# Expert layer of a vision tower: the down product with the intermediate values as PE's loaded operand

## The chip, the core and the metric

One program on one core of a Trainium2 chip. The metric is the device time of one launch in microseconds (us). PE is TensorE, PEld its weight loads, DVE VectorE, ACT ScalarE, POOL GpSimd, SP the engine that issues most of the DMAs. A matmul on PE loads one operand into the array (128 rows by up to 128 columns) and streams the other one past it. All data are float32.

## What is computed

A two-layer tower on 16 images of 56 x 56 tokens and a class token, 64 wide. Only its mixture of experts matters here. Each token goes to one of 8 experts, which takes at most C = 7843 tokens into `buf`; then two products with a width of F = 256 between them:

```python
hmid = jax.nn.relu(jnp.einsum('ecd,edf->ecf', buf, w1) + b1[:, None, :])
ybuf = jnp.einsum('ecf,efd->ecd', hmid, w2) + b2[:, None, :]
```

## The kernel before

The program runs five stages one after the other, with all engines meeting between them: window attention (A), a gated memory (B), routing and experts (R), an image recurrence (D) and slice attention (E). The names of tiles in the profile begin with the stage's letter. The change is in R alone.

R first works out each token's slot, and POOL scatters the tokens' rows into `xb` in HBM (8 experts of 7936 rows, 64 wide). Then the experts run in S = 64 steps, 8 to an expert. A step takes 1024 rows (the last of an expert 768) as a block of 128 partitions by 512 (384) columns, so that a partition holds 8 (6) rows of 64 values. `wide(n)` is that column count. One step, in the order of its data:

- SP fetches the block from `xb` into `xs` (L1174), up to four blocks ahead.
- turn-in (`turn_in`, L1208): PE transposes it, 128 columns at a time, so that the 64 values of a row lie on partitions, for two halves b of the rows at once; DVE copies the result from PSUM bank `px` to `xt` (L1353).
- up (L1220): w1 is loaded, 64 rows by 128 columns, and `xt` streamed, 512 columns; 4 matmuls, for two halves f of the 256 intermediate values and the two b.
- relu with b1: ACT for b = 0 (L1283), DVE for b = 1 (L1369), from PSUM into `hm`, which has the intermediate values on partitions. `hm` takes the tiles `nth` and `run` in turn, and those are its names in the profile.
- down (`down`, L1232): w2 is loaded, 128 rows by 64 columns, and `hm` streamed, 512 columns; 4 matmuls into bank `pd`, where the 64 results of a row lie on partitions.
- ACT adds b2, one value per partition, and copies to `yt` (L1287, in the profile R_cum).
- turn-out (`turn_out`, L1241): PE transposes back, so that rows lie on partitions; DVE copies to `ys` (`leave`, L1359).
- SP stores `ys` to `yb` (L1184). Stage D gathers from `yb` on POOL (L1491).

Each engine's order is written out by hand, with waits on semaphores. On PE an iteration n is up(n), turn-in(n+1), turn-out(n-1), down(n). On DVE it is the two relus of n, the copy of n+1, leave(n-1). SP's is fetch(n+3), then the wait for leave(n) and the store of n. All weights of the stage come as one tile, `pack_x` (L1166).

Of the kernel before, what the change touches and what calls it, by code (L numbers as in the profile page):

```python
# [6 lines left out]
ALU = mybir.AluOpType  # L7
ACT = mybir.ActivationFunctionType
AX = mybir.AxisListType

B, D, SIDE = 16, 64, 56
# [11 lines left out]
E, F = 8, 256  # L23
# [17 lines left out]
    "e": (("sel", 128), ("wxt", SH * (D + 1)), ("wsl", G), ("unit", D + 1), ("bsl", SH * G), ("temp", SH),  # L41
          ("wfa", SH * (D + 1)), ("wqt", 2 * D), ("wvt", 2 * D), ("wkt", D), ("wout", SH * D)),
    "f": (("ident", 128), ("bo", 1)),
    "x": (("w1", E * F), ("w2", 2 * E * D), ("b1", 2 * E), ("b2t", E), ("ident", 128)),
}


# [60 lines left out]
def bc(ap, shape):  # L108
    return ap.to_broadcast(shape)
# [987 lines left out]
def routing_and_experts(nc, a, lg, y2, xb, yb, gidx, keepp):  # L1097
    with ExitStack() as ctx:
        m = Mem(nc, ctx, "R")
# [6 lines left out]
        L, eq, X, oh, cum, nth, run = (m.sb(n, [128, N, E]) for n in ("L", "eq", "X", "oh", "cum", "nth", "run"))  # L1106
# [7 lines left out]
        w1 = part["w1"].rearrange("p (e f) -> p e f", e=E)  # L1114
        w2 = part["w2"].rearrange("p (e h d) -> p e h d", e=E, h=2)
        b1, b2, ident = part["b1"].rearrange("p (e h) -> p e h", h=2), part["b2t"], part["ident"]
        ps = m.ps("ps", [128, 4096])
        steps = [(e, r, min(2 * BLK, CAPP - r)) for e in range(E) for r in range(0, CAPP, 2 * BLK)]
        S, LX, LY = len(steps), 4, 3
# [8 lines left out]
        scattered, w_in = m.sems("scattered w_in")  # L1128
        x_in = m.sems(" ".join(f"x_in{u}" for u in range(LX)))
        y_out = m.sems(" ".join(f"y_out{u}" for u in range(LY)))  # L1130
        xt_done, xtc_done, up_done, relu_a, relu_v, down_done, ytc_done, yt_done, ys_done = m.sems(
            "xt_done xtc_done up_done relu_a relu_v down_done ytc_done yt_done ys_done")
        m.open()
        flat = lambda t: t[:].rearrange("p n e -> p (n e)")
        spare = lambda t, k: flat(t)[:, BLK * k:BLK * k + BLK]
        hm = [flat(t)[:, 0:4 * BLK].rearrange("p (b f t) -> p b f t", b=2, f=2) for t in (nth, run)]
        xs, xt = [spare(X, k) for k in range(LX)], [spare(X, LX + k) for k in range(2)]
        yt, ys = [spare(cum, k) for k in range(2)], [spare(cum, 2 + k) for k in range(LY)]
        bank = lambda k: ps[:, BLK * k:BLK * k + BLK]
        px, pd, py = bank(0), bank(1), bank(2)  # L1140
        ph = [[bank(3 + 2 * b + f) for f in range(2)] for b in range(2)]

        def wide(n):
            return steps[n][2] // 2
# [5 lines left out]
        with nc.Block() as block:  # L1150
# [38 lines left out]
            @block.tensor  # L1189
            def _(pe):  # L1190
                pe.wait_ge(loads_in, 80)
                pe.wait_ge(ready, 1)
                pe.wait_ge(oh_done, 1)
                for j, n in cuts:
                    nc.tensor.matmul(ps[:, j:j + n], later[:], flat(oh)[:, j:j + n], start=True, stop=True).then_inc(after_done, 1)
                for k, (j, n) in enumerate(cuts):
                    pe.wait_ge(cum_done, k + 1)
                    nc.tensor.matmul(ps[:, j:j + n], ones[:], flat(oh)[:, j:j + n], start=True, stop=True).then_inc(tot_done, 1)
                mm, turn = nc.tensor.matmul, nc.tensor.transpose
                pe.wait_ge(totc_done, len(cuts))  # L1200
                pe.wait_ge(w_in, 16)

                def turn_in(n):
                    pe.wait_ge(x_in[n % LX], 16 * (n // LX + 1))
                    if n >= 1:
                        pe.wait_ge(xtc_done, n)
                    for j in range(0, wide(n), 128):
                        last = turn(px[:, j:j + 128], xs[n % LX][:, j:j + 128], ident)  # L1208
                    last.then_inc(xt_done, 1)

                def up(n):
                    e, k = steps[n][0], wide(n)
                    pe.wait_ge(xtc_done, n + 1)
                    for f in range(2):
                        if n >= 1:
                            pe.wait_ge(relu_a, 2 * n - 1 + f)
                            pe.wait_ge(relu_v, 2 * n - 1 + f)
                        for b in range(2):
                            s = slice(64 * b, 64 * b + 64)
                            last = mm(ph[b][f][:, 0:k], w1[s, e, 128 * f:128 * f + 128], xt[n % 2][s, 0:k],  # L1220
                                      start=True, stop=True)
                        last.then_inc(up_done, 1)

                def down(n):
                    e, k = steps[n][0], wide(n)
                    if n >= 1:
                        pe.wait_ge(ytc_done, n)
                    for f in range(2):
                        pe.wait_ge(relu_a, 2 * n + 1 + f)
                        pe.wait_ge(relu_v, 2 * n + 1 + f)  # L1230
                        for b in range(2):
                            last = mm(pd[64 * b:64 * b + 64, 0:k], w2[:, e, f], hm[n % 2][:, b, f, 0:k],  # L1232
                                      start=f == 0, stop=f == 1, skip_group_check=True)
                    last.then_inc(down_done, 1)

                def turn_out(n):
                    pe.wait_ge(ytc_done, n + 1)
                    if n >= 1:
                        pe.wait_ge(ys_done, n)
                    for j in range(0, wide(n), 128):  # L1240
                        last = turn(py[:, j:j + 128], yt[n % 2][:, j:j + 128], ident)  # L1241
                    last.then_inc(yt_done, 1)

                turn_in(0)
                for n in range(S + 1):
                    if n < S:
                        up(n)
                    if n + 1 < S:
                        turn_in(n + 1)
                    if n >= 1:  # L1250
                        turn_out(n - 1)
                    if n < S:
                        down(n)

            @block.scalar
            def _(act):
                A = nc.scalar.activation
                for dst, src in ((upto, "c_upto"), (ones, "c_ones"), (real, "c_real"), (slot, "c_slot")):
                    act.dma_start(dst[:], a[src]).then_inc(loads_in, 16)

                def totals(k):
                    j, n = cuts[k]
                    c = slice(4 * k, 4 * k + n // (B * E))
                    act.wait_ge(tot_done, k + 1)
                    A(tot[:, :, :, c], ps[:, j:j + n].rearrange("p (c b e) -> p e b c", b=B, e=E), ACT.Copy).then_inc(totc_done, 1)

                for k, (j, n) in enumerate(cuts):
                    act.wait_ge(after_done, k + 1)
                    A(flat(cum)[:, j:j + n], ps[:, j:j + n], ACT.Copy).then_inc(cum_done, 1)
                    if k:  # L1270
                        totals(k - 1)
                totals(len(cuts) - 1)
                act.wait_ge(sub_done, 1)
                A(flat(X), flat(X), ACT.Exp).then_inc(exp_done, 1)
                act.wait_ge(w_in, 16)
                act.wait_ge(prb_done, 1)
                for n in range(S):
                    e, k = steps[n][0], wide(n)
                    for f in range(2):
                        act.wait_ge(up_done, 2 * n + f + 1)  # L1280
                        if n >= 2:
                            act.wait_ge(down_done, n - 1)
                        A(hm[n % 2][:, 0, f, 0:k], ph[0][f][:, 0:k], ACT.Relu, bias=b1[:, e, f:f + 1]).then_inc(relu_a, 1)  # L1283
                    act.wait_ge(down_done, n + 1)
                    if n >= 2:
                        act.wait_ge(yt_done, n - 1)
                    A(yt[n % 2][:, 0:k], pd[:, 0:k], ACT.Identity, bias=b2[:, e:e + 1]).then_inc(ytc_done, 1)  # L1287

            @block.vector
            def _(dve):  # L1290
                V = nc.vector
# [61 lines left out]
                    V.tensor_copy(xt[n % 2][:, 0:wide(n)], px[:, 0:wide(n)]).then_inc(xtc_done, 1)  # L1353

                def leave(n):
                    dve.wait_ge(yt_done, n + 1)
                    if n >= LY:
                        dve.wait_ge(y_out[n % LY], 16 * (n // LY))
                    V.tensor_copy(ys[n % LY][:, 0:wide(n)], py[:, 0:wide(n)]).then_inc(ys_done, 1)  # L1359

                turned(0)
                for n in range(S + 1):
                    if n < S:
                        e, k = steps[n][0], wide(n)
# [896 lines left out]
def packed(a, c):  # L2261
# [4 lines left out]
    def twice(v):  # L2266
        return np.concatenate([v.reshape(D, -1)] * 2, 0)
# [24 lines left out]
    for j, n in enumerate("ifo"):  # L2292
# [23 lines left out]
    g["pack_f"] = join("f", {"ident": c["c_ident"], "bo": twice(a["s_b_out"])})  # L2316
    px = {"w1": np.tile(a["e_w1"].transpose(1, 0, 2).reshape(D, -1), (2, 1)),
          "w2": a["e_w2"].reshape(E, 2, 128, D).transpose(2, 0, 1, 3), "b1": a["e_b1"].reshape(E, 2, 128).transpose(2, 0, 1),
          "b2t": twice(np.ascontiguousarray(a["e_b2"].T)), "ident": c["c_ident"]}
    g["pack_x"] = join("x", px)  # L2320
    g["xw"] = a["xw"]
    for name in ("c_upto", "c_ones", "c_real", "c_slot"):
# [48 lines left out]
```

## Time and profile before

| | us |
|---|---|
| median of 3 runs | 4077.23 (4071.42 to 4077.73) |
| profiled execution | 4100.62 |
| its span in the trace | 4098.8 |
| busy PE / PEld | 3110.8 / 1792.4 |
| busy DVE / ACT / POOL | 2513.4 / 2134.2 / 2577.7 |

The busy times are sums over five stages with different limits, so the share that an engine has of the whole span says little about one of them. What bounds the stage of the change is read from the stretch that it takes, some 2163 to 2468 us from the span's start. A row of the timeline gives the start, the time from there to the end of the last instruction merged into it, the engine, line, operation, tiles (out<-in) and the count. A matmul's time has the array's latency in it, so rows of matmuls overlap, and how long a block holds PE is read from start to start. A float32 matmul appears as two products, each with a weight load; a transpose as one. The shape of a PE row is loaded rows * loaded columns, then rows x streamed columns. PEclk is TensorE's granted clock as a share of 2.4 GHz, so 0.50 is 1.2 GHz.

### The profile page before, as it was taken

To read this page: it belongs to the slowest core of one execution; us is meant where nothing else is said; L and a number is where in the kernel's file an instruction comes from. 1 tells how busy PE (TensorE), PEld (TensorE's weight loads), DVE (VectorE), ACT (ScalarE), POOL (GpSimd) and SP (SyncE) were. 2 spreads that over 40 slices of the span, in tenths; PEclk is the share of its full clock that TensorE was granted. 3 is DMA by queue.
4 is the path that set the end of the run, shared out by engine and by line. 5 is a ranking of instruction groups with operands and counts; after the bars stand their busy time and mean duration, and the time that the engine had idled before them with its cause. 6 is when DMAs were issued, how large, how long until landed. Compare 5 with 4: busy or idle time off the path is not lost. (4 is left out here: it accounts for less than half of the span.)

```text
span 4098.8 us, 68523 instructions
## 1 busy us (share of the span) xinstructions
PE 3110.8 (76%) x25536; PEld 1792.4 (44%) x25536; DVE 2513.4 (61%) x3049; ACT 2134.2 (52%) x3049; POOL 2577.7 (63%) x1541
## 2 busy tenths in 40 slices
PE   8999998799999993000008995777767999999997
PEld 6777776355555552000003442333323455555555
DVE  7888888688888885100004552444437777777872
ACT  5666665677777772000003444778754555455542
POOL 7777775488877880677770006777717666667661
PEclk9999999899999996555559997899879999999997
DMA  1111110122222211111102332455420122112211
GB/s 42 38 42 38 38 42 31 62 75 88 72 73 77 66 46 67 56 42 41 41 15 96 110 107 80 127 127 133 123 94 22 44 58 56 54 54 62 56 52 43
DMA packets 245667, 265.62 MB, mean 65 GB/s; under 512 B 81320, under 2 KB 163788, under 8 KB 245149
## 3 DMA queue, kind: packets, MB, share of 16 engines
q1 hardware_dynamic: 211102, 226.95, 17.6%
q0 software_dynamic: 25600, 21.10, 3.0%
q10 hardware_dynamic: 8640, 13.19, 0.9%
q8 instruction: 210, 3.44, 0.4%
q14 instruction: 115, 0.94, 0.1%
HBM read 127.14 MB, written 139.15 MB: 65 GB/s over the span
## 5 line engine op out<-in xcount | busy, mean ns | idle before, releaser
L1491 POOL DMA_INDIRECT D_row<-yb,D_idx x400 | 389.0, 973 | 438.8 <-DMA D_prob<-keepp 317.2
L2148 POOL TENSOR_TENSOR E_w<-E_w,E_rs 128x1024 f32<-128x1024 f32 x200 | 380.4, 1902 | 313.0 <-DVE E_rs L2071 313.0
L1382 POOL DMA_INDIRECT xb<-R_row,R_si x400 | 388.9, 972 | 213.0 <-issue 121.5
L181 POOL TENSOR_TENSOR A_kmask<-A_ksb,A_pack_a 128x3584 f32<-128x3584 f32 x56 | 356.4, 6364 | 152.6 <-ACT A_ksb L328 152.6
L1208 PE MATMUL R_ps<-R_pack_x,R_X 128*128 128x128 f32 x248 | 42.0, 292 | 538.3 <-DMA R_X<-xb 538.3
L1353 DVE COPY R_X<-R_ps 128x512 f32<-128x512 f32 x64 | 42.6, 665 | 509.8 <-PE R_ps L1208 509.8
L1283 ACT ACTIVATE R_nth<-R_ps,R_pack_x 128x512 f32<-128x512 f32 x64 | 44.0, 688 | 557.6 <-PE R_ps L1220 557.6
L2142 POOL TENSOR_TENSOR E_hs<-E_w 128x512 f32<-128x512 f32 x200 | 254.7, 1273 | 85.6 <-ACT E_w L2021 85.6
L1208 PEld LDWEIGHTS R_ps<-R_pack_x,R_X 128*128 128x128 f32 x248 | 26.5, 143 | 585.4 <-issue 585.4
L2021 ACT ACTIVATE E_w<-E_w 128x1024 f32<-128x1024 f32 x200 | 211.4, 1057 | 135.2 <-DVE E_w L2063 132.8
L2055 DVE TENSOR_REDUCE E_mx<-E_lg 128x16 f32<-128x1024 f32 x200 | 237.3, 1187 | 68.3 <-PE E_lg L1860 67.7
L1860 PE MATMUL E_lg<-E_wxs,E_ya 64*128 64x512 f32 x800 | 241.6, 678 | 34.2 <-DVE E_w L2063 32.1
L410 DVE COPY A_vbd<-A_v 128x512 f32<-128x512 f32 x392 | 248.7, 680 | 15.3 <-PE A_v L268 15.2
L2063 DVE TENSOR_TENSOR E_w<-E_lg,E_mx 128x1024 f32<-128x1024 f32 x200 | 243.2, 1216 | 1.4
L2017 ACT ACTIVATE E_ob<-E_o 128x128 f32<-128x128 f32 (+1 forms) x187 | 51.9, 278 | 326.1 <-PE E_o L1902 305.3
L1895 PEld LDWEIGHTS E_o<-E_wts,E_mo 128*64 128x64 f32 x2992 | 166.5, 143 | 122.3 <-issue 113.2
L1895 PE MATMUL E_o<-E_wts,E_mo 128*64 128x128 f32 (+1 forms) x2992 | 212.3, 287 | 2.3 <-ACT E_ob L2017 2.2
L2027 ACT ACTIVATE E_wts<-E_wt 128x512 f32<-128x512 f32 (+1 forms) x400 | 210.2, 577 | 0.4 <-PE E_wt L1881 0.3
L268 PE MATMUL A_v<-A_pack_a,A_vm 128*128 128x128 f32 x1568 | 203.5, 275 | 5.9 <-DVE A_vbd L410 4.4
L1872 PE MATMUL E_z<-E_w,E_yk 128*64 128x512 f32 (+1 forms) x800 | 208.0, 598 | 0.0
L1881 PE MATMUL E_wt<-E_pack_f,E_w 128*128 128x128 f32 (+1 forms) x1600 | 207.8, 273 | 0.0
L268 PEld LDWEIGHTS A_v<-A_pack_a,A_vm 128*128 128x128 f32 x1568 | 178.3, 141 | 63.8 <-issue 52.2
(302 smaller groups left out, 8266.1 us busy)
## 6 DMA issues: line engine op xcount, KB each, us to landing
xb<-B_blank SPq DMA_DIRECT2D x62, 256.0 KB, 4.0
R_X<-xb SPq DMA_DIRECT2D x56, 256.0 KB, 2.9
yb<-R_cum SPq DMA_DIRECT2D x56, 256.0 KB, 2.0
B_x<-h SPq DMA_DIRECT2D x25, 512.0 KB, 4.4
h<-B_hh SPq DMA_DIRECT2D x25, 512.0 KB, 3.7
y<-B_yt SPq DMA_DIRECT2D x25, 512.0 KB, 2.6
R_row<-y SPq DMA_DIRECT2D x25, 512.0 KB, 3.3
A_xg<-in_xw SPq DMA_DIRECT2D x56, 224.0 KB
```

The source lines that it names most:

```text
L181: nc.gpsimd.tensor_tensor(kmask[i % 2][:], bc(ksb[i % 2][:].unsqueeze(2), [128, J, H, Q]), bc(head_of_row[:].unsqueeze(1).unsqueeze(3), [1 ...
L268: last = turn(V3[n % 3][:, 128 * w:128 * w + 128], vm[i % 2][:, 4 * k + w].rearrange("p h q -> p (h q)"), ident[:])
L410: V.tensor_copy(vbd[:, 4 * k:4 * k + 4], V3[n % 3][:].rearrange("p (w d) -> p w d", w=4)).then_inc(vbd_done, 1)
L1382: pool.indirect_dma_start(out=xb, out_offset=bass.IndirectOffsetOnAxis(ap=si[:, B * c + b:B * c + b + 1], axis=0), in_=row[c % U][:, D * r ...
L1491: pool.indirect_dma_start(out=row[n % LR][:, k, b], out_offset=None, in_=yb, in_offset=bass.IndirectOffsetOnAxis(ap=idx[:, c, i:i + 1], ax ...
L1860: last = mm(LG[:, BANK[b]], ya[i % 3][HALF[b], t], wxs[HALF[b], :], start=True, stop=True)
L1895: last = mm(o[HALF[b], 0:k], mo[n % 2][:, b, q], wts[:, g % KEPT, b, 128 * q:128 * q + k], start=q == 0, stop=q == SQ - 1, skip_group_chec ...
L2021: A(wf, wf, ACT.Exp).then_inc(exp_done, 1)
L2055: V.tensor_reduce(mx[g % 3][:], l3, AX.X, ALU.max).then_inc(mx_done, 1)
L2063: TT(w[:, g % SLOTS].rearrange("p b (h g) -> p (b h) g", g=G), l3, bc(mx[g % 3][:].unsqueeze(2), [128, 2 * SH, G]), ALU.subtract).then_inc ...
L2142: TT(hs[g % 2][:], w4[:, :, 0], w4[:, :, 1], ALU.add).then_inc(hs_done, 1)
L2148: TT(w3, w3, bc(rs[g % 3][:].unsqueeze(2), [128, 2 * SH, G]), ALU.mult).then_inc(w_done, 1)
```

## The change

In the down product the operands change places. PE now loads `hm`, 128 intermediate values by 128 rows, and streams the 64 columns of w2. For each 128 columns j of the block, each b and each f there is one matmul, which accumulates over f: 16 in a full step, 12 in a narrow one, where there were 4. The results have rows on partitions and go to one of two PSUM banks, `pd[n % 2]`. The turn-out, ACT's pass with b2 and the tile `yt` go away. DVE's `leave` adds b2 as it copies from PSUM, so b2 is packed as 8 x 64 values on every partition, where it was 8 per partition. On PE, down(n-1) stands where the turn-out of n-1 stood, and down(n) is gone from the end of the iteration; it waits for leave(n-2), which frees its bank.

```diff
-    "x": (("w1", E * F), ("w2", 2 * E * D), ("b1", 2 * E), ("b2t", E), ("ident", 128)),
+    "x": (("w1", E * F), ("w2", 2 * E * D), ("b1", 2 * E), ("b2t", E * D), ("ident", 128)),
...
-        px, pd, py = bank(0), bank(1), bank(2)
+        px, pd = bank(0), [bank(1), bank(2)]
...
                 def down(n):
                     e, k = steps[n][0], wide(n)
-                    if n >= 1:
-                        pe.wait_ge(ytc_done, n)
+                    if n >= 2:
+                        pe.wait_ge(ys_done, n - 1)
                     for f in range(2):
                         pe.wait_ge(relu_a, 2 * n + 1 + f)
                         pe.wait_ge(relu_v, 2 * n + 1 + f)
+                    for j in range(0, k, 128):
                         for b in range(2):
-                            last = mm(pd[64 * b:64 * b + 64, 0:k], w2[:, e, f], hm[n % 2][:, b, f, 0:k],
-                                      start=f == 0, stop=f == 1, skip_group_check=True)
+                            for f in range(2):
+                                last = mm(pd[n % 2][:, j + 64 * b:j + 64 * b + 64], hm[n % 2][:, b, f, j:j + 128], w2[:, e, f],
+                                          start=f == 0, stop=f == 1, skip_group_check=True)
                     last.then_inc(down_done, 1)
-
-                def turn_out(n):
...
                     if n >= 1:
-                        turn_out(n - 1)
-                    if n < S:
-                        down(n)
+                        down(n - 1)
...
-                    act.wait_ge(down_done, n + 1)
-                    if n >= 2:
-                        act.wait_ge(yt_done, n - 1)
-                    A(yt[n % 2][:, 0:k], pd[:, 0:k], ACT.Identity, bias=b2[:, e:e + 1]).then_inc(ytc_done, 1)
...
                 def leave(n):
-                    dve.wait_ge(yt_done, n + 1)
+                    dve.wait_ge(down_done, n + 1)
...
-                    V.tensor_copy(ys[n % LY][:, 0:wide(n)], py[:, 0:wide(n)]).then_inc(ys_done, 1)
+                    e, k = steps[n][0], wide(n)
+                    TT(ys[n % LY][:, 0:k].rearrange("p (s d) -> p s d", d=D), pd[n % 2][:, 0:k].rearrange("p (s d) -> p s d", d=D),
+                       bc(b2[:, D * e:D * e + D].unsqueeze(1), [128, k // D, D]), ALU.add).then_inc(ys_done, 1)
```

The new down product is L1234, the new leave L1348. PE's order at the start of the steps, before (L1208 turn-in, L1220 up, L1232 down, L1241 turn-out; the shape is that of the result, the count that of the matmuls as written):

```order
L1208 MATMUL R_ps<-R_pack_x,R_X 128x128 x4
L1220 MATMUL R_ps<-R_X,R_pack_x 128x512 x4
L1208 MATMUL R_ps<-R_pack_x,R_X 128x128 x4
L1232 MATMUL R_ps<-R_nth,R_pack_x 64x512 x4
L1220 MATMUL R_ps<-R_X,R_pack_x 128x512 x4
L1208 MATMUL R_ps<-R_pack_x,R_X 128x128 x4
L1241 MATMUL R_ps<-R_pack_x,R_cum 128x128 x4
L1232 MATMUL R_ps<-R_run,R_pack_x 64x512 x4
```

and now:

```order
L1208 MATMUL R_ps<-R_pack_x,R_X 128x128 x4
L1220 MATMUL R_ps<-R_X,R_pack_x 128x512 x4
L1208 MATMUL R_ps<-R_pack_x,R_X 128x128 x4
L1220 MATMUL R_ps<-R_X,R_pack_x 128x512 x4
L1208 MATMUL R_ps<-R_pack_x,R_X 128x128 x4
L1234 MATMUL R_ps<-R_pack_x,R_nth 128x64 x16
```

The first down product stood before the second up and now stands behind it and behind the third turn-in; from then on each iteration is an up, a turn-in and the down of the step before.

PE's order at the end of the steps, before:

```order
L1220 MATMUL R_ps<-R_X,R_pack_x 128x512 x4
L1208 MATMUL R_ps<-R_pack_x,R_X 128x128 x3
L1241 MATMUL R_ps<-R_pack_x,R_cum 128x128 x4
L1232 MATMUL R_ps<-R_nth,R_pack_x 64x512 x4
L1220 MATMUL R_ps<-R_X,R_pack_x 128x384 x4
L1241 MATMUL R_ps<-R_pack_x,R_cum 128x128 x4
L1232 MATMUL R_ps<-R_run,R_pack_x 64x384 x4
L1241 MATMUL R_ps<-R_pack_x,R_cum 128x128 x3
```

and now:

```order
L1220 MATMUL R_ps<-R_X,R_pack_x 128x512 x4
L1208 MATMUL R_ps<-R_pack_x,R_X 128x128 x3
L1234 MATMUL R_ps<-R_pack_x,R_run 128x64 x16
L1220 MATMUL R_ps<-R_X,R_pack_x 128x384 x4
L1234 MATMUL R_ps<-R_pack_x,R_nth 128x64 x16
L1234 MATMUL R_ps<-R_pack_x,R_run 128x64 x12
```

The last turn-out, which stood behind the last down and ACT's pass on it, is gone; the last two down products follow each other.

## Rows read from the trace of the kernel before

**Rows 1.** Windows: stretch, its us, busy us of each engine (instructions), PEclk, DMA.

```profile
2280.00:2320.00 40.00, 40.00 (x207) 17.35 (x205) 22.92 (x35) 17.75 (x27) 0.00 (x0) 1.00 0.37 115
```

**Rows 2.** Timeline of PE, one full step and the next one's start.

```profile
2300.53 0.66 PE L1208 MATMUL R_ps<-R_pack_x,R_X 128*128 128x128 f32 x4
2301.03 0.60 PE L1241 MATMUL R_ps<-R_pack_x,R_cum 128*128 128x128 f32 x4
2301.56 1.94 PE L1232 MATMUL R_ps<-R_nth,R_pack_x 128*64 128x512 f32 x8
2303.43 1.99 PE L1220 MATMUL R_ps<-R_X,R_pack_x 64*128 64x512 f32 x8
2305.34 0.66 PE L1208 MATMUL R_ps<-R_pack_x,R_X 128*128 128x128 f32 x4
```

**Rows 3.** Waits of POOL: who, for whom, us in all, times, longest.

```profile
POOL D_row L1491 <- DMA D_prob<-keepp: 317.2, 1, 317.2
```

**Rows 4.** Timeline of PE, the down product of a narrow step.

```profile
2464.61 1.51 PE L1232 MATMUL R_ps<-R_run,R_pack_x 128*64 128x384 f32 x8
```

**Rows 5.** Timeline of PE and its loads around L772, in stage B.

```profile
915.36 0.14 PEld L702 LDWEIGHTS B_PD<-B_pack_b,B_k 128*128 128x128 f32 x1
915.47 1.86 PEld L772 LDWEIGHTS B_PB<-B_pack_b,B_yy 128*128 128x128 f32 x16
...
915.57 1.86 PE L772 MATMUL B_PB<-B_pack_b,B_yy 128*128 128x16 f32 x16
917.28 0.31 PE L701 MATMUL B_PC<-B_pack_b,B_vw 128*128 128x128 f32 x1
```

**Rows 6.** Timeline of PE's loads at L734, in stage B.

```profile
1103.65 1.01 PEld L734 LDWEIGHTS B_PB<-B_wk 128*64 128x64 f32 x32 [0.81 <-issue]
```

**Rows 7.** Timeline of PE, DVE and ACT at the steps' start and end.

```profile
2169.79 2.28 PE L1232 MATMUL R_ps<-R_nth,R_pack_x 128*64 128x512 f32 x8
...
2169.90 0.69 DVE L1353 COPY R_X<-R_ps 128x512 f32<-128x512 f32 x1 [0.28 <-PE R_ps L1208]
...
2466.17 0.58 ACT L1287 ACTIVATE R_cum<-R_ps,R_pack_x 128x384 f32<-128x384 f32 x1 [1.45 <-PE R_ps L1232]
...
2467.39 0.56 DVE L1359 COPY R_cum<-R_ps 128x384 f32<-128x384 f32 x1 [1.98 <-PE R_ps L1241]
```

**Rows 8.** Timeline of DVE in a full step.

```profile
2304.60 1.61 DVE L1369 TENSOR_SCALAR R_run<-R_ps,R_pack_x 128x512 f32<-128x512 f32 x2 [2.01 <-PE R_ps L1220]
...
2306.72 0.68 DVE L1359 COPY R_cum<-R_ps 128x512 f32<-128x512 f32 x1
```

**Rows 9.** Groups of DVE by form: busy us, mean ns of one, idle before.

```profile
L1645 DVE TENSOR_TENSOR D_x<-D_pt,D_hx 128x512 f32<-128x512 f32 x48 | 33.2, 692 | 37.9 <-PE D_pt L1506 37.9
```

**Rows 10.** DMA issues: count, KB each, median us from issue to landing.

```profile
R_X<-xb SPq DMA_DIRECT2D x56, 256.0 KB, 2.9
...
R_pack_x<-in_pack_x SPq DMA_DIRECT2D x1, 1612.0 KB, 7.4
```

**Rows 11.** Timeline of SP's queue around the load of the weights' pack.

```profile
1655.19 0.43 SPq L1166 DMA_DIRECT2D R_pack_x<-in_pack_x  x1
1670.23 0.32 SPq L1157 DMA_DIRECT2D R_row<-y  x1
```

**Rows 12.** Windows (columns as in rows 1) of stage B.

```profile
1395.70:1399.10 3.40, 2.31 (x21) 2.10 (x21) 3.37 (x3) 3.02 (x5) 3.40 (x2) 1.00 0.00 0
1399.10:1402.50 3.40, 3.40 (x32) 3.40 (x32) 2.31 (x2) 1.02 (x2) 3.27 (x2) 0.50 0.58 160
```

**Rows 13.** Timeline of PE: L772 and L688 there, and L688 at 919.

```profile
1395.23 1.86 PE L772 MATMUL B_PB<-B_pack_b,B_yy 128*128 128x16 f32 x16
...
1399.10 2.08 PE L688 MATMUL B_PB<-B_q,B_k 64*128 64x128 f32 x16 [1.09 <-DVE B_lgs L1072]
1400.94 1.82 PE L688 MATMUL B_PD<-B_q,B_k 64*128 64x128 f32 x16
...
919.46 1.16 PE L688 MATMUL B_PB<-B_q,B_k 64*128 64x128 f32 x16 [1.10 <-DVE B_lgs L1072]
920.42 1.09 PE L688 MATMUL B_PD<-B_q,B_k 64*128 64x128 f32 x16
```

More of the change, by code:

```diff
@@ L1130, in routing_and_experts @@
         y_out = m.sems(" ".join(f"y_out{u}" for u in range(LY)))
-        xt_done, xtc_done, up_done, relu_a, relu_v, down_done, ytc_done, yt_done, ys_done = m.sems(
-            "xt_done xtc_done up_done relu_a relu_v down_done ytc_done yt_done ys_done")
+        xt_done, xtc_done, up_done, relu_a, relu_v, down_done, ys_done = m.sems(
+            "xt_done xtc_done up_done relu_a relu_v down_done ys_done")
         m.open()
@@ L1137, in routing_and_experts @@
         xs, xt = [spare(X, k) for k in range(LX)], [spare(X, LX + k) for k in range(2)]
-        yt, ys = [spare(cum, k) for k in range(2)], [spare(cum, 2 + k) for k in range(LY)]
+        ys = [spare(cum, k) for k in range(LY)]
         bank = lambda k: ps[:, BLK * k:BLK * k + BLK]
-        px, pd, py = bank(0), bank(1), bank(2)
+        px, pd = bank(0), [bank(1), bank(2)]
         ph = [[bank(3 + 2 * b + f) for f in range(2)] for b in range(2)]
@@ L1230, in down @@
                         pe.wait_ge(relu_v, 2 * n + 1 + f)
+                    for j in range(0, k, 128):
                         for b in range(2):
-                            last = mm(pd[64 * b:64 * b + 64, 0:k], w2[:, e, f], hm[n % 2][:, b, f, 0:k],
-                                      start=f == 0, stop=f == 1, skip_group_check=True)
+                            for f in range(2):
+                                last = mm(pd[n % 2][:, j + 64 * b:j + 64 * b + 64], hm[n % 2][:, b, f, j:j + 128], w2[:, e, f],
+                                          start=f == 0, stop=f == 1, skip_group_check=True)
                     last.then_inc(down_done, 1)
-                def turn_out(n):
[L1237 to L1242, printed above, removed]
                 turn_in(0)
@@ L2318, in packed @@
           "w2": a["e_w2"].reshape(E, 2, 128, D).transpose(2, 0, 1, 3), "b1": a["e_b1"].reshape(E, 2, 128).transpose(2, 0, 1),
-          "b2t": twice(np.ascontiguousarray(a["e_b2"].T)), "ident": c["c_ident"]}
+          "b2t": np.tile(a["e_b2"].reshape(1, -1), (128, 1)), "ident": c["c_ident"]}
     g["pack_x"] = join("x", px)
```

## Prediction

> **What bounds the kernel now.** I read the windows of the expert stage first. From 2200 to 2440 PE is busy for the whole of each of six windows (40.00 of 40.00 us) at a granted clock of 1.00, while DVE is busy for 22.92 us and ACT for 17.75 in the one that stands for them [rows 1]. So the stage lasts as long as PE's instructions stand in a row, and what another engine does matters only if it makes PE wait. Next I read the timeline of one step on PE [rows 2]. From one turn-in to the next it is 2305.34 - 2300.53 = 4.81 us: turn-in 0.50, turn-out 0.53 (2301.03 to 2301.56), down 1.87 (2301.56 to 2303.43), up 1.91. Between starts there is no gap that a releaser ended. The transposes show one product each and every other matmul two (4 as written, 8 in the row), each with its own weight load.
>
> The stage is serial with what is around it: the gathers of the next stage on POOL waited 317.2 us in all, until its first loads landed [rows 3], and these are issued after the last store. A microsecond more or less on PE is one of the kernel. There are 64 steps, 8 experts with 7 of 512 columns and one of 384.
>
> **The change, part by part.** *Removed from PE, in each full step:* the turn-out and the old down, 0.53 + 1.87 = 2.40 us [rows 2]. Transposes among themselves start 0.11 apart (0.60 less the 0.27 of one, over three), and a narrow step has one fewer, so its turn-out is 0.42; its old down is shorter by what its row is, 1.94 - 1.51 = 0.43, so 1.44 [rows 2, 4]. Together 1.86. From these two widths, 128 streamed columns cost 0.107 us (0.43 over four passes).
>
> *Added to PE:* 16 matmuls with a 128x128 weight load and 64 streamed columns each (12 in a narrow step). In the trace that is 32 loads and 32 products (24). The stage has no such row, but another stage has a close one: L772 loads 128x128 f32 values, which are an intermediate too, and streams 16 columns [rows 5]. Its 16 products stand behind transposes, as the new ones will, and from the first of them to the next matmul it is 917.28 - 915.57 = 1.71 us. The 16 loads took 1.86 us with the last one's own 0.19 in it, so (1.86 - 0.19) / 15 = 0.111 us apart. As the columns alone would take 0.013, it is the load that sets this pace. The question is whether 64 columns, 0.053 us of streaming, fit beside a load of 0.111. The nearest row is L734: 64-column loads and 64 streamed columns, two halves of the array at once. Its 16 pairs of loads took 1.01 us, 0.14 of it the last one's own, so a pair each 0.058 [rows 6]. Columns alone are 0.053 there, so the load ran beside them. I take 0.111 for every load after the sixteenth.
>
> So 32 products take 1.71 + 16 x 0.111 = 3.49 us. Behind them stands up, which uses the array in two halves of rows: between the last turn-out and the first down, which change shape as well, 0.53 - 3 x 0.11 = 0.20 goes by where it is 0.11 among transposes [rows 2], so such a change costs 0.09. But 3.49 counts to the next matmul's start, 0.11 after the last product, of which 0.05 is that product's streaming and the rest is a load that then begins later anyway: +0.06, with 0.05 either way. The new block is 3.55 us, and in a narrow step 3.55 - 8 x 0.111 = 2.66.
>
> *Sum on PE:* 3.55 - 2.40 = +1.15 us in 56 steps and 2.66 - 1.86 = +0.80 in 8: 64.4 + 6.4 = **+70.8 us**. A full step becomes 5.96 us.
>
> *The ends.* At the start, the first down moves behind the second up, and that one needs the second turned block, which DVE's copy has at 2169.90 + 0.69 = 2170.59; PE had the old down in that time from 2169.79, so it now idles 0.8. In return that down leaves the stretch of low clock, where its row is 2.28 against 1.94: -0.3 [rows 2, 7]. At the end ACT's bias pass and the last turn-out go: DVE's last pass began 2467.39 - 2466.17 = 1.2 us after ACT's, and now takes its place [rows 7]. Together -0.7.
>
> *Off the path.* ACT loses its 64 bias passes; nothing waits for ACT. DVE's copy of 0.68 becomes an add from PSUM with a bias from SBUF; a pass of that shape with two inputs, one in PSUM, takes 0.69 [rows 8, 9]. Its four passes come to some 2.9 us of 5.96. Where the cover is gone: up needs the turned block of its step, and DVE ends that 0.7 us after turn-in at the earliest, behind leave (until some 0.9 us after up's start) and two relus; the relus start 1.2 us after up does (2304.60 against 2303.43), so leave is out of their way, and the copy is done about 3.4 us into the step, 2.6 before it is due [rows 2, 8]. A leave slower by less than 2 us costs nothing.
>
> The new wait: down(n) waits on PE for ys_done of step n-2, with the next up and turn-in queued behind. That add ends about 0.9 us after down(n-2) does, some 5 us before down(n). PSUM has two banks for it. On SP the load of block n+4 is queued behind the store of block n, which now waits for the end of the later down; it is issued about 1.3 us after down(n) ends and needed 5.96 + 1.91 after it. That leaves 6.5 us for a landing of 2.9 [rows 10]. The weights' pack grows by 504 columns, 252 KB on 1612; it landed 7.4 us after 1655.19, and the next thing on SP went out at 1670.23, so 1.2 us more lie in that slack [rows 10, 11].
>
> **The sum.** +70.8 - 0.7 = +70.1. The profiled execution took 4100.62 us (span 4098.8), 23.4 above the median of 4077.23; against it the sum gives 4170.7. The stage runs at full clock and waits for no transfer, so I add the same microseconds to the median: **4147 us**. Bounds for the block of 0.05 a step (3.2 us), 1 for the ends and 6 for how far the three runs are apart (4071.42 to 4077.73) give 4137 to 4160 for this case.
>
> **The rivals.**
> *Loads and products take turns.* If a full 128x128 load can't run beside the product ahead of it, L772's 0.111 is 0.098 of load and 0.013 of columns, and with 64 columns a product is 0.151. Then 0.040 more for each of 56 x 32 + 8 x 24 = 1984 products: +79, so **4227**. For it: L772 alone doesn't rule it out, and L734's halves of the array aren't the whole. Against it: the transposes stand 0.11 apart [rows 2], which is the 0.107 that their 128 columns need, though each has a full 128x128 load. 6 in 100.
>
> The Trainium skill has a rule for this rival: "TensorE: Matmul & The Clock Gate", in Part 3 under The mechanism, says that a weight load overlaps with matmuls in flight only where the two use different row groups, and all the new loads use every row. By that rule the time would be that of this rival. The same page prices a load at its columns over 1.2 GHz, an estimate of 0.107 us for 128, close to L772's pace.
>
> *The clock falls.* In the stage with L772 it fell to 0.50 at 1399.1 and stayed there to 1402.5, after PE had spent its time on L772, some transposes and 1.09 us of idling [rows 12, 13]. L688, which came next, then took 1.84 us where it takes 0.96 at full clock (1399.10 to 1400.94 against 919.46 to 920.42), a factor of 1.9 [rows 13]. If every new down block lost the clock, 3.55 us would become 6.8: +3.25 x 56 and +2.4 x 8, about +200, so **4350**. Against it: the new block has no idling in it and streams more columns per load than L772, and up, at full rate, stands between blocks. The sequence at 915 to 920 with the same L772 kept its clock [rows 5, 13]. 4 in 100.
>
> *The load is quicker than L772's, and the change gains.* A turned load of 128 columns is recorded at 0.14 us, L772's at 0.19 [rows 5]. If the new loads were as short, the 64 columns would set the pace at L734's 0.058: 32 x 0.058 + 0.15 = 2.0 us in place of 2.40, -0.40 x 56 and about -0.3 x 8, so -25: **4052**. The point from which it decides is (2.40 - 0.15) / 32 = 0.070 us a product; below it the change gains. Against it: L772 is the same form of load, f32, 128 rows by 128 columns, not a transpose, and took 0.111 in a row. 4 in 100.
>
> *Something between,* within 0.2% of before (about 8 us, the least that a measurement of this kernel can tell from no change): it needs a product at 0.066 to 0.075 us, which no row suggests. 2 in 100.
>
> **How the numbers follow.** The forecast has 84 in 100. Its own bounds hold most of that; I widen them to 4132 and 4176, since block and shape change are put together from another stage's rows. Faster by over 0.2% 0.04, within 0.2% 0.02, slower 0.94.
>
> **What would show it.** In the changed profile: L1234 with 32 products in a full step, its loads 0.111 apart; a step of 5.96 us; PE still busy in whole windows at clock 1.00; ACT's bias pass and the turn-out gone; no wait of down for DVE's add, none of turn-in for its load; DVE's add at about 0.69. Loads 0.15 apart mean the first rival, windows below 1.00 the second, loads under 0.07 apart the third. PE waiting for DVE or a DMA would make my account of the cover wrong.

## The result and the profile after

| | before, us | after, us |
|---|---|---|
| median of 8 runs each | 4079.14 (4071.42 to 4086.85) | 4153.22 (4146.66 to 4160.09) |
| profiled execution | 4100.62 | 4153.52 |
| its span | 4098.8 | 4151.7 |

The ratio is 1.018 (95% interval 1.0167 to 1.0193): the change makes the kernel slower by 74.1 us. 4147 was forecast.

The windows of the expert stage first, columns as in [rows 1]; the first and the third of eight such rows from 2200 to 2520:

```profile
2200.00:2240.00 40.00, 40.00 (x295) 31.42 (x295) 19.05 (x28) 9.42 (x14) 0.00 (x0) 1.00 0.28 91
...
2280.00:2320.00 40.00, 40.00 (x295) 31.35 (x294) 19.06 (x28) 9.42 (x14) 0.00 (x0) 1.00 0.27 90
```

PE is busy throughout at full clock, as in [rows 1]. What differs is the second number: PEld, the weight loads, from 17.35 us of 40 to 31.35. The timeline of PE and its loads for one full step, which answers to [rows 2]:

```profile
2289.37 0.66 PE L1208 MATMUL R_ps<-R_pack_x,R_X 128*128 128x128 f32 x4
2289.86 3.68 PE L1234 MATMUL R_ps<-R_pack_x,R_nth 128*128 128x64 f32 x32
2293.48 1.99 PE L1220 MATMUL R_ps<-R_X,R_pack_x 64*128 64x512 f32 x8
2295.40 0.55 PE L1208 MATMUL R_ps<-R_pack_x,R_X 128*128 128x128 f32 x3
...
2289.76 3.65 PEld L1234 LDWEIGHTS R_ps<-R_pack_x,R_nth 128*128 128x128 f32 x32
```

A step is 2295.40 - 2289.37 = 6.03 us (6.02 in the steps before it) where it was 4.81. Turn-in and up are as they were, 0.49 and 1.92. The turn-out and the old down, 2.40, have become 2293.48 - 2289.86 = 3.62. The loads stand (3.65 - 0.19) / 31 = 0.112 us apart.

DVE in the same stretch, and the end of the stage on PE and DVE:

```profile
2293.59 0.69 DVE L1348 TENSOR_TENSOR R_cum<-R_ps,R_pack_x 128x512 f32<-128x512 f32 x1 [2.75 <-PE R_ps L1234]
2294.66 1.61 DVE L1359 TENSOR_SCALAR R_nth<-R_ps,R_pack_x 128x512 f32<-128x512 f32 x2 [0.38 <-PE R_ps L1220]
...
2538.34 2.84 PE L1234 MATMUL R_ps<-R_pack_x,R_run 128*128 128x64 f32 x24
...
2541.22 0.56 DVE L1348 TENSOR_TENSOR R_cum<-R_ps,R_pack_x 128x384 f32<-128x384 f32 x1 [1.99 <-PE R_ps L1234]
```

The new add takes 0.69, and DVE then still waits 0.38 for up before the relus [rows 8]. The last add stands right behind the last product; ACT's pass and the turn-out of [rows 7] are gone. The whole stage, from the first turn-in at 2160.64 to that add's end at 2541.78, is 381.1 us where it was 304.9 (2163.09 to 2467.95). The wait of POOL for the next stage's first loads grew alike, from the 317.2 of [rows 3]:

```profile
POOL D_row L1481 <- DMA D_prob<-keepp: 394.0, 1, 394.0
```

The two spans differ by only 52.9 us, since the profiled execution of before spent 23 us more outside the stage (2.5 ahead of it, 20.9 behind it), in work that the change doesn't touch; the medians, 74.1 apart, agree with the stage within some 2 us.

### The profile page after: what moved, and what is told of

It is laid out like the page before. It is cut to its first block and busy times, and to the rows that moved or that the text cites. A ratio compares the mean times of both kernels' runs of the same rounds, so it can differ in the third digit from the quotient of the medians.

```text
span 4151.7 us, 70780 instructions
## 1 busy us (share of the span) xinstructions
PE 3161.4 (76%) x26760; PEld 1944.0 (47%) x26760; DVE 2517.5 (61%) x3049; ACT 2090.8 (50%) x2985; POOL 2578.3 (62%) x1541
## 5 line engine op out<-in xcount | busy, mean ns | idle before, releaser
L1208 PE MATMUL R_ps<-R_pack_x,R_X 128*128 128x128 f32 x248 | 42.0, 292 | 538.2 <-DMA R_X<-xb 538.2
L1208 PEld LDWEIGHTS R_ps<-R_pack_x,R_X 128*128 128x128 f32 x248 | 26.5, 143 | 586.0 <-issue 586.0
```

## The experiments

Each was run beside the kernel before on the same chip; the times in us are medians, the ratios are to before, whose median was 4073.0 beside the first four and 4080.1 beside the other three. The kernels with 128 columns, one half f, no turn-out and 16 columns don't compute the layer: they leave out or misplace a part of its results.

| kernel | time | ratio (95%) | a full step |
|---|---|---|---|
| 128 columns streamed | 4155.2 | 1.019 (1.018 to 1.021) | 6.08 |
| one half f | 4043.3 | 0.991 (0.989 to 0.993) | 4.24 |
| loads in column halves | 4061.9 | 0.9975 (0.996 to 0.999) | 4.52 |
| old down, no turn-out | 4053.0 | 0.995 (0.9925 to 0.997) | 4.37 |
| two adds on DVE | 4158.9 | 1.020 (1.018 to 1.022) | 6.02 |
| 16 columns streamed | 4337.6 | 1.063 (1.0595 to 1.066) | 7.8 to 11.4 |
| down in the old place | 4195.9 | 1.029 (1.027 to 1.0315) | 6.66 |

**Twice the columns.**

```diff
-                                last = mm(pd[n % 2][:, j + 64 * b:j + 64 * b + 64], hm[n % 2][:, b, f, j:j + 128], w2[:, e, f],
+                                o = min(j + 64 * b, BLK - 128)
+                                last = mm(pd[n % 2][:, o:o + 128], hm[n % 2][:, b, f, j:j + 128],
+                                          w2[:, e].rearrange("p h d -> p (h d)"),
```

> The changed kernel with each product of the new down streaming 128 columns of w2 (both halves f) in place of 64; its results are not the layer's. If the weight loads set the pace and products run beside them, 128 columns (0.107 us) still fit beside a load of 0.112: the step stays at 6.02 us and the time at 4153, within 0.2%. If loads and products took turns, each of 1984 products would cost 0.053 us more: about 4258.

The time is that of the change. PE and its loads in one step of this kernel:

```profile
2289.82 0.66 PE L1208 MATMUL R_ps<-R_pack_x,R_X 128*128 128x128 f32 x4
...
2284.13 3.65 PEld L1235 LDWEIGHTS R_ps<-R_pack_x,R_run 128*128 128x128 f32 x32
2287.91 0.30 PEld L1220 LDWEIGHTS R_ps<-R_X,R_pack_x 64*128 64x128 f32 x4
```

The 32 loads take the same 3.65 us. From the first of them to up's it is 3.78 where the change has 2293.48 - 2289.76 = 3.72: 0.06 more a step, about the 64 extra columns (0.053) of the last product alone. So columns are hidden beside the loads except at the block's end. Loads and products don't take turns.

**Half the products.**

```diff
-                            for f in range(2):
+                            for f in range(1):
...
-                                          start=f == 0, stop=f == 1, skip_group_check=True)
+                                          start=f == 0, stop=True, skip_group_check=True)
```

> The changed kernel with only the first half f of the intermediate values in the down product, so 16 products of a full step and 12 of a narrow one are left out, and with them half of the sum over f. If the block is a row of loads 0.112 us apart, a full step loses 16 x 0.112 = 1.79 us and a narrow one 1.34: 4153 - 111 = 4042. If what the change added were waits around the block and not the products in it (for leave, for a change of shape), the loss would be well under half of that: above 4100.

```profile
2287.36 0.66 PE L1208 MATMUL R_ps<-R_pack_x,R_X 128*128 128x128 f32 x4
2287.85 1.90 PE L1234 MATMUL R_ps<-R_pack_x,R_run 128*128 128x64 f32 x16
2289.68 1.99 PE L1220 MATMUL R_ps<-R_X,R_pack_x 64*128 64x512 f32 x8
2291.60 0.66 PE L1208 MATMUL R_ps<-R_pack_x,R_X 128*128 128x128 f32 x4
```

That is the timeline of PE: the block is 2289.68 - 2287.85 = 1.83 us, 1.79 less, and the time 110 less where 111 was expected. What the change added is the products, at 0.112 each; beyond 16 of these the block has 0.04 us.

**The loads cut in column halves.**

```diff
-                                last = mm(pd[n % 2][:, j + 64 * b:j + 64 * b + 64], hm[n % 2][:, b, f, j:j + 128], w2[:, e, f],
-                                          start=f == 0, stop=f == 1, skip_group_check=True)
+                                for s in range(0, 128, 64):
+                                    last = mm(pd[n % 2][s:s + 64, j + 64 * b:j + 64 * b + 64],
+                                              hm[n % 2][:, b, f, j + s:j + s + 64], w2[:, e, f],
+                                              start=f == 0, stop=f == 1, skip_group_check=True)
```

> The changed kernel with each 128-column load cut in two loads of 64 columns, one for each half of the array's columns, and the same 64 columns streamed through both: 64 products of half the width in a full step. If the halves load and stream at once as L734's do, a pair stands 0.058 us apart, the block takes 31 x 0.058 + 0.16 = 1.97 us, with 0.09 for one more change of shape, and a full step 4.48 us against 4.81 of the kernel before: 4079 - 21 = 4058. If the halves took turns, 64 x 0.058 = 3.7 us and the time would be that of the changed kernel, about 4155.

PE and its loads:

```profile
2286.09 0.66 PE L1208 MATMUL R_ps<-R_pack_x,R_X 128*128 128x128 f32 x4
2286.68 2.09 PE L1235 MATMUL R_ps<-R_pack_x,R_run 128*64 128x64 f32 x64
2288.70 1.99 PE L1220 MATMUL R_ps<-R_X,R_pack_x 64*128 64x512 f32 x8
2290.61 0.66 PE L1208 MATMUL R_ps<-R_pack_x,R_X 128*128 128x128 f32 x4
...
2286.68 1.95 PEld L1235 LDWEIGHTS R_ps<-R_pack_x,R_run 128*64 128x64 f32 x64 [0.17 <-issue]
```

64 loads take 1.95 us with the last one's 0.14: a pair each (1.95 - 0.14) / 31 = 0.058, the pace of L734 in [rows 6]. The step is 4.52. This computes the layer as it should be, keeps the turn-out away, and is faster than both kernels: by 0.25% (0.1 to 0.4) than before, and by 84 (from the ratios) to 91 us (from the medians) than the change. Against before that is less than expected: 21 us were expected, the medians are 11 apart, and the stage in this profile is 16.9 us shorter (287.99 against 304.86). That 4061.9 stands near the 4058 is in part chance, as that sum set out from 4079 and the kernel before took 4073.0 here.

**The removed part alone.** In the kernel before:

```diff
                     if n >= 1:
-                        turn_out(n - 1)
-                    if n < S:
-                        down(n)
+                        down(n - 1)
...
+                    if n >= 1:
+                        with_bias(n - 1)
+                with_bias(S - 1)
...
                 def leave(n):
-                    dve.wait_ge(yt_done, n + 1)
+                    dve.wait_ge(ytc_done, n + 1)
...
-                    V.tensor_copy(ys[n % LY][:, 0:wide(n)], py[:, 0:wide(n)]).then_inc(ys_done, 1)
+                    V.tensor_copy(ys[n % LY][:, 0:wide(n)], yt[n % 2][:, 0:wide(n)]).then_inc(ys_done, 1)
```

`with_bias` is ACT's pass with b2, moved behind the relus of the next step.

> The kernel before with its old down product, moved to where the change puts it, and without the turn-out: ACT's pass with the bias goes straight to DVE's copy and the store, so the results lie the wrong way in memory. This is the removed part of the change alone. Four transposes 0.109 us apart go, 0.44 us of a full step and 0.33 of a narrow one: 4079 - 27 = 4052. The change of shape between transposes and down (0.09) stays. If the turn-out was hidden behind other work, the time stays at 4079.

PE's timeline of one step:

```profile
2287.82 0.66 PE L1208 MATMUL R_ps<-R_pack_x,R_X 128*128 128x128 f32 x4
2288.41 1.94 PE L1232 MATMUL R_ps<-R_nth,R_pack_x 128*64 128x512 f32 x8
2290.28 1.99 PE L1220 MATMUL R_ps<-R_X,R_pack_x 64*128 64x512 f32 x8
2292.19 0.66 PE L1208 MATMUL R_ps<-R_pack_x,R_X 128*128 128x128 f32 x4
```

4053.0, and a step of 2292.19 - 2287.82 = 4.37: four transposes less, 0.44, and no wait in their place. Of the 27 us expected the medians show 20 (13 to 31 from the ratio's interval) and the stage in the profile 24.6; the 4053.0 is so near to 4052 because the kernel before was faster here than the 4079 of the sum. So the two parts are apart: taking the turn-out away gives 0.44 a step, exchanging the operands costs 6.02 - 4.37 = 1.65.

**DVE's cover.**

```diff
+                    TT(spare(cum, LY + n % 3)[:, 0:k].rearrange("p (s d) -> p s d", d=D), pd[n % 2][:, 0:k].rearrange("p (s d) -> p s d", d=D),
+                       bc(b2[:, D * e:D * e + D].unsqueeze(1), [128, k // D, D]), ALU.add)
                     TT(ys[n % LY][:, 0:k].rearrange("p (s d) -> p s d", d=D), pd[n % 2][:, 0:k].rearrange("p (s d) -> p s d", d=D),
```

> The changed kernel with DVE's add done twice in each step, the first time into spare columns. DVE has 0.69 us more in each step, 3.6 of 6.02. If DVE is covered as the prediction says (the turned block is ready some 2.6 us before it is due), the time stays at 4153, within 0.2%. If leave stood in the way of the relus or of the next up, each step would grow by up to 0.69: up to 4197.

DVE's timeline, one step:

```profile
2286.88 0.69 DVE L1348 TENSOR_TENSOR R_cum<-R_ps,R_pack_x 128x512 f32<-128x512 f32 x1 [2.75 <-PE R_ps L1234]
2287.48 0.68 DVE L1350 TENSOR_TENSOR R_cum<-R_ps,R_pack_x 128x512 f32<-128x512 f32 x1
2288.08 1.47 DVE L1361 TENSOR_SCALAR R_nth<-R_ps,R_pack_x 128x512 f32<-128x512 f32 x2
2289.47 0.68 DVE L1341 COPY R_X<-R_ps 128x512 f32<-128x512 f32 x1
2292.90 0.69 DVE L1348 TENSOR_TENSOR R_cum<-R_ps,R_pack_x 128x512 f32<-128x512 f32 x1 [2.75 <-PE R_ps L1234]
```

The second add uses up the 0.38 us ahead of the relus, but DVE is idle for 2.75 us behind the copy, and the step stays at 6.02 (2292.90 - 2286.88). The ratio's interval overlaps that of the change.

**Fewer columns.**

```diff
-                                last = mm(pd[n % 2][:, j + 64 * b:j + 64 * b + 64], hm[n % 2][:, b, f, j:j + 128], w2[:, e, f],
+                                last = mm(pd[n % 2][:, j + 64 * b:j + 64 * b + 16], hm[n % 2][:, b, f, j:j + 128], w2[:, e, f, 0:16],
```

> The changed kernel with each product streaming 16 of the 64 columns of w2, so three quarters of the results are not made. If the loads alone set the pace, they stay 0.112 us apart; only the last product of a block is 0.04 shorter, 64 x 0.04 = 2.6 us: about 4150. If the columns counted beside the loads, 0.040 less for each of 1984 products: about 4074. If a row of loads with few columns makes the granted clock fall, as it did behind L772, windows of the stage stand below 1.00 and the time lies above 4200.

Less work, and some 180 us more than the change. Windows of this kernel, one of 40 us and three shorter ones:

```profile
2280.00:2320.00 40.00, 40.00 (x209) 29.97 (x207) 13.11 (x20) 6.47 (x10) 0.00 (x0) 0.67 0.18 56
...
2286.90:2290.30 3.40, 3.40 (x15) 2.85 (x17) 0.69 (x1) 0.00 (x0) 0.00 (x0) 0.50 0.00 0
...
2293.70:2297.10 3.40, 3.40 (x33) 3.40 (x31) 0.56 (x1) 0.00 (x0) 0.00 (x0) 1.00 0.00 0
2297.10:2300.50 3.40, 3.40 (x12) 1.70 (x12) 1.64 (x3) 0.92 (x2) 0.00 (x0) 0.51 0.46 131
```

and PE's timeline there, which begins inside a down block, so that its first row has the last 20 of 32 products:

```profile
2284.73 4.43 PE L1234 MATMUL R_ps<-R_pack_x,R_nth 128*128 128x16 f32 x20
2289.09 3.79 PE L1220 MATMUL R_ps<-R_X,R_pack_x 64*128 64x512 f32 x8
2292.81 0.90 PE L1208 MATMUL R_ps<-R_pack_x,R_X 128*128 128x128 f32 x3
2293.50 3.75 PE L1234 MATMUL R_ps<-R_pack_x,R_run 128*128 128x16 f32 x32
2297.18 2.93 PE L1220 MATMUL R_ps<-R_X,R_pack_x 64*128 64x384 f32 x8
```

The clock goes up and down while PE is never idle. It is 0.50 at the end of the first down block and in the up behind it, which takes 3.79 us where it has 1.99; 1.00 in the second down block (from 2293.70); and 0.51 behind that, so that the up of the narrow step takes 2.93 where the change has 1.56. The only edit is the columns, and ahead of the fall near 2297 PE did a down block of 16-column products without idle time. At full clock the loads are no closer than with 64 columns: 32 products took 3.75 us, the change's 3.68. Full steps take from 7.8 to 11.4 us, as the clock falls.

**The place on PE.**

```diff
-                    if n >= 1:
-                        down(n - 1)
+                    if n < S:
+                        down(n)
```

> The changed kernel with the down product of a step where the old one stood, behind the same step's up and turn-in, so that the order on PE is not moved. The relus of a step end 2304.60 + 1.61 - 2303.43 = 2.78 us after its up begins; PE would come to down 2.31 after it. If the old turn-out's 0.44 us had covered the relus, PE now waits about 0.5 us for them in each step: 4153 + 32 = 4185. If the relus are not in the way, the time stays at 4153.

```profile
2289.91 0.66 PE L1208 MATMUL R_ps<-R_pack_x,R_X 128*128 128x128 f32 x4
2290.97 3.76 PE L1234 MATMUL R_ps<-R_pack_x,R_nth 128*128 128x64 f32 x32 [0.40 <-DVE R_nth L1359]
2294.66 1.99 PE L1220 MATMUL R_ps<-R_X,R_pack_x 64*128 64x512 f32 x8
```

PE's timeline shows the wait for DVE's relu, 0.40 us behind the transposes. The step is 0.64 longer (6.66), more than the 0.5 expected. From the turn-in to the down it is 2290.97 - 2289.91 = 1.06 where the change has 0.49: the 0.40 of waiting and 0.17 by which the transposes' row ends later than the next block begins in the change. The other 0.07 is in the block (2294.66 - 2290.97 = 3.69 against 3.62), whose first load now waits as well: it begins 0.03 us ahead of the first product, and 0.10 ahead of it in the change. The time is 42.7 above the change's. So moving down by an iteration is what lets the turn-out go without a wait.

## Why the prediction came out

**The bound.** PE, in a row and at full clock, before and after [rows 1]. Right: every window is full, and taking work from PE's row shows in the time at its size for half the products (110 of 111 us); for the turn-out the interval, 13 to 31 us, has the 27 in it.

**What goes.** 2.40 us of a step [rows 2]. Right for its part that is the turn-out: 0.44 for four transposes, measured alone.

**What comes: the pace.** 0.111 was taken from L772 [rows 5], and that 64 columns fit beside it from L734 [rows 6]. Measured 0.112, with 64 columns and with 128.

**What comes: the block's end.** This term was too small. 3.55 was forecast and 3.62 measured. From one turn-in of three transposes to the next, an expert's eight steps, it is 46.77 us where it was 37.40, and 8 x 9.37 = 75.0 where 70.8 was forecast: 4.2 of the 6.1 us by which the forecast of +70.1 fell short of the profiled stage (76.2). Between the medians (74.1) it fell short by 4.0. I had put +0.06 behind 3.49 for the last product and the change of shape; it is 3.62 - 3.49 = 0.13. The halved block has the same end: 1.83 less 15 x 0.112 leaves 0.15, as 3.62 less 31 x 0.112 does. And the run with 128 columns shows that the last product's columns are hidden by nothing, since 64 more of them lengthen the block by 0.06.

**The ends.** -0.7 was forecast. In the profiled stage they come to about +1: 76.2 less the 75.0 of the steps. PE's timeline at the start of the stage, and the window of the second up there:

```profile
2166.29 1.11 PE L1208 MATMUL R_ps<-R_pack_x,R_X 128*128 128x128 f32 x4
2168.19 3.62 PE L1220 MATMUL R_ps<-R_X,R_pack_x 64*128 64x512 f32 x8 [0.78 <-DVE R_X L1341]
```

```profile
2168.20:2171.40 3.20, 3.20 (x8) 1.17 (x8) 0.75 (x1) 0.69 (x1) 0.00 (x0) 0.50 0.00 0
```

and the same two of the kernel with 128 columns streamed, which has the same order on PE:

```profile
2169.21 1.99 PE L1220 MATMUL R_ps<-R_X,R_pack_x 64*128 64x512 f32 x8 [0.78 <-DVE R_X L1343]
```

```profile
2169.30:2171.10 1.80, 1.80 (x8) 0.59 (x8) 0.72 (x1) 0.69 (x1) 0.00 (x0) 1.00 0.00 0
```

The idle time ahead of the second up is there as forecast, 0.78. But that up ran at a granted clock of 0.50 (1.2 GHz) in the one execution, 3.62 us, and at 1.00 (2.4 GHz) in the other, 1.99. The profiles of the five other kernels with this order (half the products, column halves, the old down moved, two adds, 16 columns) have 3.67, 3.73, 3.69, 3.65 and 3.68 for it, so half rate is what six of seven show. This is the term that was missed: the forecast gave back 0.3 us for the down that leaves the stretch of low clock, and put nothing for the up that takes its place there, 1.6. With the idle 0.8, the -0.3 and the -1.2 of the end it makes +0.9, near what the stage shows. Why one execution was at full rate there stays open.

**The cover.** DVE, the wait for leave and SP were taken to cost nothing. Right for DVE, by two adds in a step. Of the wait for leave and SP the trace shows no row of PE waiting in the steps. The wait for leave has more room than the forecast's 5 us: in the change the add of one `run` block ended at 2287.56 + 0.69 = 2288.25, and the next product into that bank began at 2295.78, 7.5 later. That moving the down is needed was not in the prediction; the run in the old place prices it at 0.64 a step.

**The rivals.** Loads and products in turns: against it, twice the columns cost 2 us and not 106. The Trainium skill's sentence for it ("TensorE: Matmul & The Clock Gate", Part 3, The mechanism, overlap only where row groups differ) does not hold here: these loads use all rows, and 0.107 us of columns disappeared beside them. The measurement decides. The same section also lets a load for a background weight buffer be pulled ahead; whether these loads are such was not tried. The clock: it did not fall in the steps with 64 columns, nor with 128, but the rival's mechanism is real, since with 16 it did. That bears out the reason against it which counted columns per load; how few columns the change could have had before its clock fell was not tried. That 4337.6 stands near the rival's 4350 is chance: the rival had every down block and nothing else at half clock, and in that run the ups were slowed as well and some down blocks were not. The quick load: against it, 0.112.

**The range.** 3.2, 1 and 6 us around 4147 give 4137 to 4157, not 4160; 4153 lies inside either.

## What to carry to other kernels

Where an operand of few columns is streamed, price the product by its load: the count of loads times the pace of a row with the same load shape, and only the last product's columns on top. Here that held with 64 and 128 columns; with 16 the clock fell, and the price no longer held. Exchanging operands to save a transpose back pays only if the new products take less than what goes: here 2.40 us, or 0.070 a product by the forecast's sum. The whole loads stood 0.112 apart; cutting them in column halves brought a pair to 0.058 and turned +1.8% into -0.25%. "TensorEngine Tiling (Array Packing)" of the Trainium skill, When to Use Tiling, advises for a streamed operand of 64 to swap the two and tile by columns, which is the old down. The runs agree with it for the product alone, 1.87 us against 3.62, but not once the way back is counted: a step takes 4.81, and 4.52 with the halves and no swap.

## What the runs showed of the hardware

Leaving out work cost 4%: with 16 columns a load in place of 64 the granted clock stood at 0.67 of 2.4 GHz over 40 us, although PE showed no idle time. And the weight loads slow down with it: 20 products took 4.43 us in a stretch at 0.50, about 0.22 each, where they stand 0.112 apart at full clock.
